# Another order of one head group's work on all engines, another allotment of the shared PSUM banks, and the row maxima joined by a reduction over pairs

## The diff under test

Each engine runs the same steps of a group in another order; the units of PSUM `M` are spread over its banks differently; and the eight row maxima, which were put together from two tiles by an elementwise maximum of two operands, now lie as pairs in one tile and are put together by a reduction over the pairs. The diff, without the parts for SyncE, for the groups `third` and part of `fourth`, and for the rest of the bank plan:

```diff
@@ -101,19 +101,19 @@
         t, b = g % NG, g // NG
         if t == 0:
             order += [("X0", g + 1, None), ("K0", g + 2, 4), ("Q", g + 2, 0), ("X1", g + 1, None), ("V4", b, 4),
-                      ("den", g - 1, 1), ("K1", g + 2, 0), ("V5", b, 4), ("X2", g + 1, None), ("lg0", b - 2, 4),
-                      ("lg1", b - 2, 1), ("mT", g + 1, 4)]
+                      ("K1", g + 2, 0), ("den", g - 1, 2), ("V5", b, 4), ("X2", g + 1, None), ("lg0", b - 2, 1),
+                      ("mT", g + 1, 3), ("lg1", b - 2, 4)]
         elif t == 1:
-            order += [("X0", g + 1, None), ("Q", g + 2, 4), ("K0", g + 2, 0), ("K1", g + 2, 3), ("xT0", b + 1, 4),
-                      ("X1", g + 1, None), ("den", g - 1, 0), ("O0", b - 1, 1), ("X2", g + 1, None), ("O1", b - 1, 4),
-                      ("xT1", b + 1, 1), ("mT", g + 1, 0)]
+            order += [("X0", g + 1, None), ("Q", g + 2, 4), ("K0", g + 2, 1), ("xT0", b + 1, 2), ("K1", g + 2, 3),
+                      ("O0", b - 1, 4), ("X1", g + 1, None), ("den", g - 1, 0), ("X2", g + 1, None), ("xT1", b + 1, 0),
+                      ("O1", b - 1, 1), ("mT", g + 1, 2)]
         elif t == 2:
...
@@ -699,19 +699,19 @@
 
                 def first(g, b):
                     add_step(g - 1, 3)
-                    ln_rsqrt(b + 1)
                     add_step(g - 1, 4)
                     add_step(g, 0)
+                    ln_rsqrt(b + 1)
+                    if b < B:
+                        add_bo(b - 1)
                     add_step(g, 1)
                     add_step(g, 2)
-                    if b < B:
-                        add_bo(b - 1)
 
                 def second(g, b):
                     add_step(g - 1, 3)
                     add_step(g - 1, 4)
+                    ctx_low(b + 1)
                     add_step(g, 0)
-                    ctx_low(b + 1)
                     add_step(g, 1)
                     add_step(g, 2)
 
@@ -723,9 +723,9 @@
...
                 def fourth(g, b):
+                    y_rsqrt(b - 1)
                     add_step(g - 1, 3)
                     add_step(g - 1, 4)
-                    y_rsqrt(b - 1)
                     add_step(g, 0)
                     add_step(g, 1)
...
@@ -945,16 +945,39 @@
                     exps(g, 0)
                     exps(g, 1)
                     exps(g, 2)
+                    o_copy(g - 1)
                     exps(g, 3)
+                    exps(g, 4)
                     v_out(b, 4)
+                    exps(g, 5)
+                    k_hi(g + 2, 1)
+                    exps(g, 6)
+                    ln_apply(b + 1)
+                    exps(g, 7)
+                    o_hi(g - 1)
+                    v_out(b, 5)
+                    exps(g, 8)
+                    exps(g, 9)
+                    exps(g, 10)
+                    max_out(g + 1)
+                    exps(g, 11)
+
+                def second(g, b):
+                    k_hi(g + 2, 0)
+                    q_hi(g + 2)
+                    exps(g, 0)
+                    xT_part(b + 1, 0)
+                    k_hi(g + 2, 1)
+                    ctx_high(b + 1)
+                    exps(g, 1)
+                    exps(g, 2)
+                    o_copy(g - 1)
+                    exps(g, 3)
                     exps(g, 4)
                     exps(g, 5)
-                    o_copy(g - 1)
-                    k_hi(g + 2, 1)
-                    ln_apply(b + 1)
                     exps(g, 6)
                     exps(g, 7)
-                    v_out(b, 5)
+                    xT_part(b + 1, 1)
                     o_hi(g - 1)
                     exps(g, 8)
                     exps(g, 9)
@@ -962,47 +985,24 @@
...
@@ -1139,11 +1139,11 @@
                         dve.wait_ge(top_done, g)
                     dve.wait_ge(x_full, XU * g + u + 1)
                     if u < QT:
-                        dve.tensor_reduce(mx_first[0:QP, pair, u:u + 1], M[0:QP, pair, 0:FIRST_KEYS], AX.X,
+                        dve.tensor_reduce(mx_parts[0:QP, pair, u, 0:1], M[0:QP, pair, 0:FIRST_KEYS], AX.X,
                                           ALU.max).then_inc(max_done, 1)
                         return
                     both = M[0:QP, pair, 0:QT * OTHER_KEYS].rearrange("p j (q n) -> p j q n", q=QT)
-                    dve.tensor_reduce(mx_other[0:QP, pair, :], both, AX.X, ALU.max).then_inc(max_done, 1)
+                    dve.tensor_reduce(mx_parts[0:QP, pair, :, 1], both, AX.X, ALU.max).then_inc(max_done, 1)
 
                 def top(g):
                     if not 0 <= g < GROUPS:
@@ -1151,8 +1151,8 @@
                     if g:
                         wait_full(dve, "mT", g - 1)
                     dve.wait_ge(max_done, 2 * XU * (g + 1))
-                    dve.tensor_tensor(out=mx[0:QP, :], in0=mx_first[0:QP].rearrange("p j q -> p (j q)"),
-                                      in1=mx_other[0:QP].rearrange("p j q -> p (j q)"), op=ALU.max).then_inc(top_done, 1)
+                    dve.tensor_reduce(mx[0:QP, :], mx_parts[0:QP].rearrange("p j q k -> p (j q) k"), AX.X,
+                                      ALU.max).then_inc(top_done, 1)
...
@@ -1268,54 +1268,54 @@
                 def first(g, b):
                     maximum(g + 1, 0)
                     maximum(g + 1, 1)
+                    q_lo(g + 2)
                     k_lo(g + 2, 0)
-                    q_lo(g + 2)
                     maximum(g + 1, 2)
                     maximum(g + 1, 3)
+                    k_lo(g + 2, 1)
                     invert(g - 1)
                     normalise(g - 1)
-                    k_lo(g + 2, 1)
                     maximum(g + 1, 4)
                     maximum(g + 1, 5)
                     top(g + 1)
+                    o_lo(g - 1)
                     keep_logits(b - 2, 0)
                     keep_logits(b - 2, 1)
-                    o_lo(g - 1)
 
                 def second(g, b):
                     maximum(g + 1, 0)
                     maximum(g + 1, 1)
                     q_lo(g + 2)
                     k_lo(g + 2, 0)
+                    xT_rest(b + 1, 0)
                     k_lo(g + 2, 1)
                     maximum(g + 1, 2)
                     maximum(g + 1, 3)
                     invert(g - 1)
-                    xT_rest(b + 1, 0)
                     normalise(g - 1)
-                    residual(b - 1, 0)
                     maximum(g + 1, 4)
                     maximum(g + 1, 5)
+                    xT_rest(b + 1, 1)
+                    residual(b - 1, 0)
+                    top(g + 1)
+                    residual(b - 1, 1)
                     o_lo(g - 1)
-                    top(g + 1)
-                    xT_rest(b + 1, 1)
-                    residual(b - 1, 1)
...
@@ -1743,58 +1743,58 @@
                     score(g, 1)
                     values(g - 1, 2)
                     score_for_max(g + 1, 1)
-                    project_v(b, 4, 0)
                     score(g, 2)
                     score(g, 3)
+                    project_v(b, 4, 0)
+                    score(g, 4)
                     project_v(b, 4, 1)
-                    score(g, 4)
-                    denominators(g - 1)
                     score(g, 5)
                     project_k(g + 2, 1)
-                    project_v(b, 5, 0)
                     score(g, 6)
                     score(g, 7)
+                    denominators(g - 1)
+                    project_v(b, 5, 0)
                     project_v(b, 5, 1)
+                    score(g, 8)
                     score_for_max(g + 1, 2)
-                    score(g, 8)
                     values(g, 0)
+                    score(g, 9)
                     values(g, 1)
-                    score(g, 9)
+                    score(g, 10)
                     logits(b - 2, 0)
-                    logits(b - 2, 1)
-                    score(g, 10)
                     score(g, 11)
                     transpose_max(g + 1)
+                    logits(b - 2, 1)
 
                 def second(g, b):
                     score_for_max(g + 1, 0)
                     project_q(g + 2)
                     project_k(g + 2, 0)
+                    transpose_x(b + 1, 0)
+                    score(g, 0)
                     project_k(g + 2, 1)
-                    score(g, 0)
-                    transpose_x(b + 1, 0)
+                    project_o(b - 1, 0, 0)
+                    score_for_max(g + 1, 1)
                     score(g, 1)
+                    values(g - 1, 2)
                     score(g, 2)
-                    score_for_max(g + 1, 1)
+                    denominators(g - 1)
                     score(g, 3)
-                    values(g - 1, 2)
                     score(g, 4)
-                    denominators(g - 1)
+                    project_o(b - 1, 0, 1)
                     score(g, 5)
-                    project_o(b - 1, 0, 0)
-                    project_o(b - 1, 0, 1)
+                    score(g, 6)
+                    score_for_max(g + 1, 2)
```

(100 more changed lines are left out.)

## What the kernel has to compute

```python
# x: (16, 224, 512), ctx_768: (16, 750, 384), all float32
# attention
q = layernorm(x) @ Wq.T + bq;  k = ctx_768 @ Wk.T + bk;  v = ctx_768 @ Wv.T + bv
attn = softmax(einsum('bihd,bjhd->bhij', q, k) / sqrt(32), axis=-1)
x = x + einsum('bhij,bjhd->bihd', attn, v).reshape(16, 224, 512) @ Wo.T + bo
# experts: gates = softmax over the two largest logits, h of 256 per expert
n = layernorm(x)
logits = einsum('bsd,ed->bse', unit(n), unit(centroids)) + einsum('bsd,ed->bse', n, w_route)
h = gelu(einsum('bsd,edh->bseh', n, w1) + b1)
x = x + einsum('bse,bsed->bsd', top2_softmax(logits), einsum('bseh,ehd->bsed', h, w2) + b2)
```

## The kernel as it stood

| what | value |
|---|---|
| median of 3 runs | 1582.69 us |
| the profiled execution: its own time, its span | 1582.59 us, 1580.8 us |
| busy over the span: PE, DVE, ACT, POOL | 1437.5, 1061.5, 846.4, 1073.2 us |
| granted TensorE clock, mean | 0.964 |
| 400 to 800 us: PE, DVE, ACT, POOL busy of 400 us | 383.49, 287.39, 225.83, 291.05 us |
| 800 to 1200 us: PE busy of 400 us | 383.33 us |
| granted TensorE clock in both of these stretches | 0.99 |
| one batch (four groups): start of the same `mx` row in the chain of waits in two batches running | 619.82 and 697.18 us |
| chain of waits over the span: PE, DVE, POOL, issue | 69%, 12%, 9%, 6% |

### Profiler output for the unedited kernel

One profiled execution on the slowest core, in us unless ns is written; L12 is line 12 of the kernel. 1 busy time (PEld: TensorE's weight loads), 2 busy tenths in 40 slices (PEclk: granted clock), 3 DMA queues, 4 the chain that ended last, 5 costly groups with the idle time before them and its releaser, 6 DMA issues.

```text
span 1580.8 us, 34266 instructions
## 1 busy us (share of the span) xinstructions
PE 1437.5 (91%) x11550; PEld 1125.9 (71%) x11550; DVE 1061.5 (67%) x1437; ACT 846.4 (54%) x1799; POOL 1073.2 (68%) x917
## 2 busy tenths in 40 slices
PE   3889999999999999999999999999999754999997
PEld 3666777776777777777777777777777443989886
DVE  5676767777777777676767777777676578444443
ACT  4455555555555565646465655555655351555554
POOL 3368686867777776777777778676777641676775
PEclk9999999999999999999999999999999775999999
DMA  5444444453536353545353535354535473677875
GB/s 183 127 103 116 133 121 135 119 152 102 169 91 172 100 165 100 157 104 164 99 159 95 159 94 165 100 159 108 158 87 148 124 257 44 120 145 131 144 138 86
DMA packets 134952, 206.74 MB, mean 131 GB/s; under 512 B 33808, under 2 KB 70832, under 8 KB 134656
## 3 DMA queue, kind: packets, MB, share of 16 engines
q1 hardware_dynamic: 120544, 173.20, 40.0%
q0 software_dynamic: 14240, 31.35, 11.1%
HBM read 64.29 MB, written 38.66 MB: 65 GB/s over the span
## 4 chain that ended last, share of the span: by engine, by line
PE 69%; DVE 12%; POOL 9%; issue 6%; ACT 3%; DMA 1%; POOLq 0%; SPq 0%; ACTq 0%; DVEq 0%
PE M L370 11%; PE M L371 10%; PE M L372 10%; PE S L1664 8%; PE O L1680 8%; POOL psum_p L574 7%; DVE mx_other L1146 4%; PE M L1641 4%; DVE mx L1154 2%; PE M L1698 2%; PE M L1896 2%; PE M L1895 2%; ACT pr L858 2%; PE M L1897 2%; PE M L1914 2%
## 5 line engine op out<-in xcount | busy, mean ns | idle before, releaser
L574 POOL TENSOR_TENSOR psum_p<-psum_p,pr 125x896 f32<-125x896 f32 x254 | 536.2, 2111 | 168.9 <-ACT pr L858 148.2
L858 ACT ACTIVATE pr<-S 125x448 f32<-125x448 f32 x768 | 385.3, 540 | 171.3 <-PE S L1664 155.3
L1142 DVE TENSOR_REDUCE mx_first<-M 112x2 f32<-112x1024 f32 x256 | 302.5, 1218 | 99.3 <-PE M L1641 98.7
L1664 PEld LDWEIGHTS S<-qst,kst 128*125 128x125 f32 x1536 | 224.5, 190 | 109.4 <-ACT pr L858 58.2
L1664 PE MATMUL S<-qst,kst 128*125 128x224 f32 x1536 | 286.4, 294 | 13.7 <-ACT pr L858 12.7
L571 POOL TENSOR_TENSOR psum_p<-pr 125x896 f32<-125x896 f32 x64 | 135.1, 2111 | 146.6 <-ACT pr L858 146.6
L1680 PE MATMUL O<-pr,v 125*32 125x224 f32 x3072 | 185.8, 364 | 2.7 <-ACT pr L858 2.7
L1146 DVE TENSOR_REDUCE mx_other<-M 112x4 f32<-112x952 f32 x128 | 141.1, 1144 | 64.3 <-PE M L1641 64.3
L826 ACT ACTIVATE kh_s<-M,bk_s 128x376 fp32r<-128x376 f32 (+1 forms) x128 | 73.7, 576 | 190.3 <-PE M L372 190.3
L370 PE MATMUL M<-ctx_h,wk_h 128*128 128x376 f32 (+1 forms) x384 | 138.6, 361 | 0.9 <-DVE ql_s L1121 0.6
L371 PE MATMUL M<-ctx_l,wk_h 128*128 128x376 f32 (+1 forms) x384 | 132.2, 344 | 0.0
(11 more groups left out here) (242 smaller groups left out, 3082.6 us busy)
## 6 DMA issues: line engine op xcount, KB each, us to landing
kst<-kh_s SPq DMA_DIRECT2D x512, 93.8 KB, 2.4
kst<-kl_s SPq DMA_DIRECT2D x256, 93.8 KB, 2.1
ctx_r<-ctxT SPq DMA_DIRECT2D x48, 375.0 KB, 3.9
qst<-qh_s SPq DMA_DIRECT2D x128, 112.0 KB, 2.9
rows_d<-x_res SPq DMA_DIRECT2D x32, 448.0 KB, 4.3
w_l<-w SPq DMA_DIRECT2D x16, 512.0 KB, 8.0
x_ln<-x SPq DMA_DIRECT2D x17, 448.0 KB, 4.9
q_own<-qh_s SPq DMA_DIRECT2D x256, 28.0 KB, 1.9
```

Source lines behind the costliest of these rows:

```text
L574: pool.tensor_tensor(out=total, in0=total, in1=tiles[half], op=ALU.add).then_inc(sum_step, 1)
L858: act.activation(pr[0:KP, (3 * g + p) % 2, j, :, :], S[0:KP, n % SB, 0:2 * NQ].rearrange("p (i n) -> p i n", i=2), ACT.Exp).then_inc(exp_d ...
L1142: dve.tensor_reduce(mx_first[0:QP, pair, u:u + 1], M[0:QP, pair, 0:FIRST_KEYS], AX.X, ALU.max).then_inc(max_done, 1)
L1664: last = pe.matmul(S[0:KP, n % SB, NQ * h:NQ * (h + 1)], kst[:, i, j, o:o + KP], qst[:, i, j, :], start=True, stop=True)
```

## Measured

The edit cost 1.5% of the run time.

| | time | ratio to before, 95% interval |
|---|---|---|
| before | 1582.4 us (median of 4) | |
| the change | 1604.86 us (median of 4, 1603.53 to 1606.36) | 1.0147 [1.0129, 1.0165] |

The kernel became 22 us slower; it had been forecast to become 27 us faster. The profiled execution took 1605.12 us with a span of 1603.3 us. The clock granted to TensorE over the whole span fell from 0.964 to 0.942.

A forecast was written before the change was run, and what follows sets the result against it. The prediction took TensorE to bound the attention's steady part, busy 383.5 of 400 us. Savings of about 23, 8 and 4.5 us were summed to 35 us, less about 9 us for new waits: 1556 us, range 1540 to 1578.

The forecast's parts named there:

- the allowance for new waits: About 9 us given back for tighter places in `second`: ScalarE's context split before the second exponential, transposed maxima two scores earlier.
- the other small root: In `first`, GpSimd's small square root comes behind the additions the denominators need; with the denominators' later place, about 8 us.
- The price of a wait: TensorE's work stays as it is; the change can only take waits away, at most about 50 us over 16 batches.
- The join of the maxima: In `second`, a one-operand reduction escapes GpSimd's additions; the 1.5 us wait goes in 15 batches, about 23 us.
- The logits' bank: Transposed maxima wait 0.3 us per batch for the logits' readout; their new bank takes that away, about 4.5 us.
- The denominators in the first group: They wait 0.5 us per batch for GpSimd; three scores later, with the root behind the additions, about 8 us saved.
- The strongest way to the other side: Banks shared by K, O and maxima cost TensorE 2.8 us per batch, near 1591 us; slower by over 0.3%: 0.08.

## Afterwards

### Why the prediction was wrong

**Main cause.** The kernel became slower because of one of the many swaps: in the last of a batch's four groups GpSimd computes the small root for the router's norm (`y_rsqrt`) ahead of the last two additions that TensorE's denominators need, and not behind them. That made TensorE wait 3.1 us in each batch and then run at half clock for several us. With this swap alone undone, the changed kernel took 1541.0 us and not 1604.9; with this swap alone made in the kernel before, it took 1672.5 us and not 1583.3.

**The step that failed** is the allowance for new waits. The prediction gave about 9 us for them and looked for them in the second group, where ScalarE's split of the context and the earlier transposed maxima seemed tight. With the root put back, no wait of TensorE longer than 0.3 us came in every batch; the longer ones were four for the transfer of the negated maxima (3.4 us in all) and two single ones of 1.3 and 1.2 us. On GpSimd the prediction priced the other small root, which moves behind the additions in the first group. The swap of the root in the fourth group, which goes the other way, was in the diff and was never priced. The trace of before had all that was needed (start us, us, engine, line):

```profile
637.04 8.89 POOL L574 TENSOR_TENSOR psum_p<-psum_p,pr 125x896 f32<-125x896 f32 x4 [2.93 <-ACT pr L858]
646.01 0.24 POOL L622 TENSOR_SCALAR ve<-mv 112x2 f32<-112x2 f32 x1
647.46 0.58 PE L1698 MATMUL M<-psum_p,ones 125*32 125x224 f32 x8
```

The additions ended at 645.93 us, the root followed from 646.01 us for 5.2 us, and TensorE began the denominators at 647.46 us: a slack of 1.5 us. A step of 5.2 us put ahead of additions with a slack of 1.5 us makes a wait of some 3.7 us; 3.62 us was measured when that was done to the kernel before. In the changed kernel the denominators come a little later against the additions: with the root put back there, the additions ended at 626.48 us and the denominators began at 628.45 us, a slack of 2.0 us, and 5.2 us put into it make a wait of about 3.2 us; 3.1 us was measured.

**The price of a wait** was also taken too low, since the prediction counted a wait as its own length only. With the root's swap the batch of the changed kernel grew by 4.87 us, of which only 2.3 us were idle time; the other 2.6 us were longer busy time, with some 6 us of products at 1.2 GHz. A wait does not always bring this: in the kernel before, the clock fell behind the wait of 1.5 us for the joined maxima in only two of ten batches; with the wait of 3.6 us, where the root alone was moved, it fell in ten of ten. The Trainium skill, in "TensorE: Matmul & The Clock Gate", section "What's actually happening", calls the half-rate state the default, which activity lifts. The trace agrees: the granted clock was 1.00 until late in the wait of 3.13 us, 0.50 from there on, and 1.00 again after about 6 us of products.

**The join of the maxima**: the prediction said that a maximum of two operands in SBUF is held while GpSimd is inside an addition, that a reduction with one operand is not, and that this saves 23 us. The mechanism is right: of the 42 elementwise joins of the kernel before between 400 and 1200 us, the 20 that began inside an addition ended 21 to 26 ns behind it, after 2.0 to 2.1 us, and the other 22 took 166 to 169 ns. The reduction never took over 173 ns, at the same place in the order and beside the same additions. The size was too small: alone in the kernel before it saved 33.5 us. It took away the wait of 1.5 us in the second group, and also the one for the logits in the first, whose reading stood behind a slow join. The Trainium skill, in "SBUF — State Buffer", section "Who interferes with whom", says that a VectorE instruction with two SBUF inputs contends with a GpSimd instruction that reads SBUF, and one with at most one such input, outside the 2-port perf modes, does not. The runs agree: 2082 ns at worst with two inputs, 173 ns with one.

**The logits' bank**: 4.5 us for the wait of 0.3 us per batch for the logits were put down to the new bank of the transposed maxima, on top of the join. That counts too much: with the new join alone and the banks of before, this wait was gone, and with the new orders and banks and the old join it was gone too. Either is enough, so the bank adds nothing here to what the join gives.

**The denominators in the first group**: 8 us were forecast for their new place three scores later, and their wait of 0.5 us per batch for GpSimd is gone from that group in the changed kernel. What it was worth by itself was not tried; with the root put back, the whole of the new orders and banks gives 9 us beyond the new join (1541.0 against 1549.9 us).

**The strongest way to the other side** was put as the banks shared by K, O and the maxima costing 2.8 us a batch, 1591 us. The side was right and the place was not: no wait for these banks above 0.2 us stood in every batch once the root was back.

### What to carry to other kernels

In a reordering, price every swap, and first those on an engine that looks off the path: for each step that moves ahead of another, compare its whole duration with the slack between the end of what it delays and the start of its reader. A chain of tiny dependent instructions counts as one long step; here sixteen of them on 112x2 values were 5.2 us. And a wait of TensorE can cost more than its length, when its clock falls with it: here 4.9 us per batch for a wait of 3.1 us. Where VectorE joins two small SBUF tiles beside a busy GpSimd, lay them out as pairs in one tile and reduce over the pairs.

### What the runs showed of the hardware that was not expected

The clock also falls where TensorE hardly waits. In the kernel before with the new join alone, TensorE ran sixteen products of 16 columns for the logits (from 659.09 us, 1.66 us), the small transpose of the maxima, and then, four score products later, those of Q and K. No wait of TensorE was over 0.2 us there, and the clock was at 0.50 for some 3.4 us (the window's bounds in us, its length, busy us of PE, PEld (the weight loads), DVE, ACT, POOL, then the granted clock, DMA share, GB/s):

```profile
658.00:660.00 2.00, 2.00 (x32) 1.52 (x25) 1.22 (x3) 1.09 (x2) 1.86 (x2) 1.00 0.84 202
660.00:662.00 2.00, 1.84 (x18) 1.36 (x17) 1.14 (x5) 0.60 (x3) 2.00 (x2) 1.00 0.00 0
662.00:664.00 2.00, 2.00 (x14) 2.00 (x12) 1.86 (x2) 0.50 (x2) 2.00 (x3) 0.59 0.11 26
664.00:666.00 2.00, 2.00 (x9) 2.00 (x9) 0.95 (x2) 0.45 (x1) 2.00 (x1) 0.56 0.67 161
```

This came in seven of ten batches, which then took 75.0 us; the others, with the same products in the same order, took 73.6 us. So such a fall costs about 1.45 us. The kernel before has a fall of 3.4 us in five of ten batches, three times at this place and twice behind the wait of 1.5 us for the maxima (77.3 to 77.5 against 75.9 us, mean 76.65 us), so that a single batch read off the trace can mislead by 1.45 us. In the new order the eight products of each half of the logits are parted by a score and the transpose, and with the root put back the clock fell there in none of the ten. That the parting is what keeps the clock up was not tested by itself.
